# Two elementwise steps of a graph-network kernel change engines: a sum goes to GpSimd, a product goes to ScalarE

## The chip, the cores and the metric

The kernel runs on one core of one Trainium2 chip. The metric is the device time of one execution in microseconds (us); of several runs the median counts. Five engines work side by side, each through its own list of instructions in the order written, and they meet at semaphores: TensorE (PE in the profile: matmuls and transposes; PEld is its weight load), VectorE (DVE), ScalarE (ACT), GpSimd (POOL) and SyncE (SP, which here only issues DMA transfers).

## The reference

There are 32 independent graphs. Each has x, 256 nodes by 256 features, and adj, 256 by 256 with mostly zeros. Per graph, with H = (adj != 0):

```
hyper(x, W, b):  xw = x @ W.T
                 Dn = 1/(H @ adj[0]),  Be = 1/(number of nodes in each hyperedge)   (0 where the sum is 0)
                 m  = Be * (H.T @ xw);   return Dn * (H @ m) + b
h  = layer_norm(relu(hyper(x, W1, b1))) * gamma + beta          # 512 wide
y  = hyper(h, W2, b2) + x
x1 = layernorm(x + y)                                           # = layernorm(2x + Dn*(...) + b2)
gcn: A = max(H, I); norm = A / sqrt(deg_i * deg_j)
out = layernorm(x1 + tanh(norm @ (x1 @ W) + b))
```

## The kernel before

All matrix products are made nearly to fp32 precision from fp32r operands: every operand is split into a high part and a low remainder (names ending in hi and lo), and a product is the sum of two or three matmuls. So almost every intermediate needs one instruction for its high part, mostly on ScalarE, and one subtraction for its low part, on VectorE or GpSimd.

Per graph g the order is this. The mask of adj is made on VectorE (clear_h, tile Hb), transposed by a DMA (turn_h) and widened on ScalarE, which also counts (widen_h, tile HT). GpSimd turns the counts into Be and splits it into Behi and Belo (invert_counts, low_be). The scaled incidence HB = Be * HT is kept as HBhi (ScalarE, scale_hb, two instructions) and HBlo = HT * Belo (GpSimd, low_hb, one instruction). TensorE forms S = H Be H.T from HT, HBhi and HBlo (form_s); S is split (Shi, Slo). Then u = x.T S (form_u), split to uhi and ulo; r = u.T W1.T (form_r); z = Dn * r + b1 on VectorE (bias_z, in two halves); v = relu(z) on ScalarE; the transpose of v (turn_v), split into vhi (ScalarE, high_v) and vlo (VectorE, split_v); hw = v G scaled by v's own statistics (form_w, bias_hw), where G is W2 times gamma with its mean taken off and bW_b the bias from beta; hw is split (hwhi on ScalarE, hwlo on GpSimd); y = Dn * (S hw) + xb on VectorE (form_y, sum_y), where xb = 2x + b2 was made before on VectorE (sum_xb). The statistics of y go to GpSimd, which makes scale and shift (y_scale: rs_y, nb_y); ScalarE makes x1 (norm_y). The second layer follows: xd, z, a, tanh, the residual res on GpSimd, its statistics, and out_t on ScalarE.

The 32 graphs run as a software pipeline. The lists are written out by hand: each engine has a slot(t, k) with steps of several graphs (t+4 for loads, t+3 for masks and HB, t+1 for z, t for hw, t-1 for y, t-3 for the output). Slots 1 to 5 are written out, the next are a loop unrolled by four, the last are written out again, then comes a drain by halves. What precedes slot 1 is a fill, also written out: there, the first graphs' steps stand one by one in the list of each engine, with the setup of the weights between them. Nothing plans or reorders: an instruction that waits holds up all that is behind it on its engine. For the steps touched here the places are:

- Fill, ScalarE: ... relu(0), high_s(1), scale_hb(2), high_v(0,0), high_v(0,1), high_u(1), widen_h(3), high_x(3), scale_hb(3), w_high, hwhi(0), relu(1) ...
- Fill, GpSimd: ... low_x(2), invert_counts(2), power_scalars(1), v_scale(0), mask_dn(1), low_be(2), low_hb(2), high_wc(3), invert_counts(3), low_hw(0), low_w, then the slots. power_scalars(1) makes sc and waits for VectorE's scalars of graph 1.
- Fill, TensorE: ... turn_v(0), form_u(1), form_w(0), form_r(1), form_s(2), form_y(0), turn_v(1), form_u(2), form_w(1), form_s(3), then the slots. form_w(g) waits for both vlo of graph g.
- Slot, GpSimd: low_be(t+2), low_hb(t+2), y_scale(t-1), v_scale(t), power_scalars(t+1), ..., low_hw(t), low_x(t+2), residual(t-2), o_scale(t-3), invert_counts(t+3).
- Slot, ScalarE: xdhi, hwhi, Shi, tanh, relu, zhi, relu, widen_h, vhi twice, xhi, scale_hb(t+3), uhi, norm_o(t-3) (tile out_t), norm_y(t) (tile x1).
- SP loads w, diagonal and x of graph t+4 once sum_xb of graph t has read x (semaphore v_xb), behind it the transpose of graph t+3.

Of the kernel before, what the change touches and what calls it, by code (L numbers as in the profile page):

```python
# [38 lines left out]
def bass_resnorm_graph_layers(nc, x, adj, W1, b1, gamma, beta, W2, b2, W, b, out):  # L39
# [43 lines left out]
    with ctx:  # L83
# [3 lines left out]
        def sem(name):  # L87
# [5 lines left out]
        tiny = sb("tiny", [P, CT])  # L93
        eps = sb("eps", [P, CT])
        minus = sb("minus", [P, CT])
# [94 lines left out]

        a_ht, a_hb, a_s, a_u, a_x = (
            sem(n) for n in ("ht_ready", "hb_hi", "s_hi", "u_hi", "x_hi"))
        a_relu0, a_relu1, a_v0, a_v1, a_w = (
# [11 lines left out]
            sem(n) for n in ("o_stats", "hw_biased", "y_summed", "xd_lo", "z_lo"))  # L205
        v_a, v_xb = (
            sem(n) for n in ("agg_biased", "xb_ready"))
# [3 lines left out]
        g_behi, g_belo, g_wc, g_hb, g_sc = (  # L211
            sem(n) for n in ("be_hi", "be_lo", "w_hi", "hb_lo", "scalars_powered"))
        g_dn, g_x, g_rv, g_w, g_ry = (
# [19 lines left out]
        def _(sp):  # L233
# [30 lines left out]
            def slot(t, k):  # L264
                if live(t, 4):
                    g, j = t + 4, k
                    if not isinstance(t, int):
                        sp.wait_ge(v_h, t + 4)
                    elif live(g, -4):
                        sp.wait_ge(v_h, g - 3)  # L270
                    load_adj(g, j)
                if live(t, 4):
                    g, j = t + 4, k
                    if live(g, -4):
                        sp.wait_ge(v_xb, g - 3)
# [36 lines left out]
            load_adj(4, 0)  # L312
            sp.wait_ge(v_xb, 1)
            load_wd(4, 0)
# [10 lines left out]
        def _(pool):  # L325
# [5 lines left out]
            nc.gpsimd.memset(tiny[:], TINY).then_inc(s_id, 1)  # L331
            nc.gpsimd.memset(eps[:], EPS).then_inc(s_id, 1)
            nc.gpsimd.memset(minus[:], -1.0).then_inc(s_id, 1)

# [4 lines left out]
                                    pattern=[[-1, P]], channel_multiplier=1).then_inc(s_id, 1)  # L339
            pool.wait_ge(s_id, 10)  # L340
            nc.gpsimd.tensor_copy(ident_bf[:], ident[:]).then_inc(s_id, 1)

            def y_scale(g, j2):
                pool.wait_ge(v_agy, g + 1)
                nc.gpsimd.tensor_tensor(ve_y[:, j2], ag_y[:, j2, :, 1], eps[:], ALU.add).then_inc(g_ey, 1)
# [29 lines left out]

            def low_hb(g, j, j2):
                pool.wait_ge(g_belo, g + 1)
                nc.gpsimd.tensor_tensor(HBlo[:, j2, :, 0:C], HT[:, j].bitcast(F32),  # L378
                                        Belo[:, j2].unsqueeze(2).to_broadcast([P, CT, C]), ALU.mult).then_inc(g_hb, 1)

# [32 lines left out]
            def slot(t, k):  # L413
                if live(t, 2):
                    low_be(t + 2, (k + 2) % 4, k % 2)
                    low_hb(t + 2, (k + 2) % 4, k % 2)
                if live(t, -1):
# [17 lines left out]
                if live(t, 3):  # L435
                    invert_counts(t + 3, (k + 1) % 2)

            high_wc(0, 0, 0)
            invert_counts(0, 0)
            low_be(0, 0, 0)  # L440
            low_hb(0, 0, 0)
            low_x(0, 0, 0)
# [37 lines left out]
        def _(act):  # L480
# [98 lines left out]
            def slot(t, k):  # L579
# [99 lines left out]
        def _(dve):  # L679
            def products(m, vec, total, spread):  # L680
# [153 lines left out]
            def slot(t, k):  # L834
# [114 lines left out]
            for c in range(CT):  # L949
# [79 lines left out]
        def _(pe):  # L1029
# [269 lines left out]
```

## Time and profile before

Three runs took 445.47, 446.10 and 446.21 us, median 446.1. The profiled execution took 446.33 us; its span, from the first to the last instruction, is 444.5 us.

| engine | busy us | share of the span | instructions |
|---|---|---|---|
| TensorE | 423.2 | 95% | 3130 |
| VectorE | 412.7 | 93% | 1087 |
| ScalarE | 326.6 | 73% | 705 |
| GpSimd | 373.1 | 84% | 708 |

The shares are averages over a fill of some 42 us, a loop and a drain of some 24 us. The chain that ended last is put down to TensorE for 86%, VectorE 8%, ScalarE 2%, DMA 1%, GpSimd 1%. A busy TensorE is not one at its peak; a gap in its row is what to look for. In rows of the timeline the first number is the start in us, the second the length, and the bracket says how long the engine had sat idle before it and for whom; consecutive instructions of one kind are one row (x2).

### The profile page before, as it was taken

The numbers are of one execution on the slowest core, as the hardware profiler recorded it, in microseconds if no ns is written. First come the engines' busy times: TensorE is split into PE (matmuls) and PEld (weight loads), VectorE is DVE, ScalarE is ACT, GpSimd is POOL, SyncE is SP. The second block draws the span as 40 slices with busy tenths as digits, with TensorE's granted clock in tenths as the row PEclk, the third lists the DMA queues.
The fourth block names the chain that finished last, engine by engine and source line by source line (L and its number), as shares of the span: only waits on it lengthen the run. The fifth ranks groups of instructions, "written<-read, shape, count | busy, mean of one in ns | idle before, by whom it ended". The sixth has DMA issues, their size and how long they took to land.

```text
span 444.5 us, 9721 instructions
## 1 busy us (share of the span) xinstructions
PE 423.2 (95%) x3130; PEld 401.0 (90%) x3130; DVE 412.7 (93%) x1087; ACT 326.6 (73%) x705; POOL 373.1 (84%) x708
## 2 busy tenths in 40 slices
PE   6779999999999999999999999999999999999982
PEld 2768999999999999999999999999999999999981
DVE  3668999999999999999999999999999999999986
ACT  3565776788787877887778778877887788775733
POOL 3665678998999999999899999999999989996643
PEclk9989999999999999999999999999999999999998
DMA  7231222321223333312233333222333432100002
GB/s 225 60 96 49 61 61 59 85 50 43 70 70 83 83 83 83 83 50 53 63 83 83 83 83 83 51 56 59 83 83 83 100 89 54 29 19 24 28 21 94
DMA packets 61262, 31.05 MB, mean 70 GB/s; under 512 B 35379, under 2 KB 60979, under 8 KB 61238
## 3 DMA queue, kind: packets, MB, share of 16 engines
q1 hardware_dynamic: 60944, 30.49, 26.9%
q8 instruction: 12, 0.20, 0.2%
q10 hardware_dynamic: 294, 0.27, 0.2%
q14 instruction: 12, 0.10, 0.1%
HBM read 18.42 MB, written 8.39 MB: 60 GB/s over the span
## 4 chain that ended last, share of the span: by engine, by line
PE 86%; DVE 8%; ACT 2%; DMA 1%; issue 1%; POOL 1%; SPq 0%; POOLq 0%; DVEq 0%
PE ps L1035 78%; PE ps L1146 6%; DMA adj_t<-in_adj_dram 1%; PE ps L1056 1%; DVE z L747 1%; PE ps L1163 1%; DVE Hb L720 1%; DVE xdlo L830 1%; DVE vlo L788 1%; DVE y L776 1%; PE ps L1072 0%; DVE a_pre L823 0%; DVE zlo L769 0%; DVE Slo L752 0%; SPq L261 0%
## 5 line engine op out<-in xcount | busy, mean ns | idle before, releaser
L395 POOL TENSOR_TENSOR hwlo<-hw,hwhi 128x512 fp32r<-128x512 f32 x31 | 46.6, 1502 | 14.2 <-ACT hwhi L585 12.1
L521 ACT ACTIVATE v<-z 128x512 f32<-128x512 f32 x64 | 40.5, 633 | 19.6 <-DVE z L747 19.6
L747 DVE SCALAR_TENSOR_TENSOR z<-ps,Dn,b_b 128x512 f32<-128x512 f32 x64 | 47.9, 748 | 7.2 <-PE ps L1035 2.0
L399 POOL TENSOR_TENSOR xlo<-x_t,xhi 128x512 fp32r<-128x512 f32 x32 | 42.5, 1328 | 6.5 <-ACT xhi L536 6.5
L360 POOL TENSOR_TENSOR res<-x,th 128x512 f32<-128x512 f32 x31 | 40.6, 1309 | 5.5 <-ACT th L557 5.5
L1035 PE MATMUL ps<-W1hi,uhi 128*128 128x512 f32 x128 | 40.0, 393 | 2.4 <-DVE W1lo L691 2.4
L575 ACT ACTIVATE x<-y,nb_y,rs_y 128x256 f32<-128x256 f32 x60 | 32.8, 594 | 11.8 <-POOL nb_y L350 11.7
L788 DVE TENSOR_TENSOR vlo<-ps,vhi 128x512 fp32r<-128x512 f32 x64 | 40.6, 674 | 0.1
L1035 PE MATMUL ps<-Ghi,vhi 128*128 128x256 f32 x248 | 39.6, 282 | 0.8 <-DVE vlo L788 0.8
L1035 PE MATMUL ps<-W1lo,uhi 128*128 128x512 f32 x128 | 39.9, 393 | 0.0
L1035 PE MATMUL ps<-W1hi,ulo 128*128 128x512 f32 x128 | 39.8, 392 | 0.0
L1035 PE MATMUL ps<-Glo,vhi 128*128 128x256 f32 x248 | 39.7, 282 | 0.0
L1035 PE MATMUL ps<-Ghi,vlo 128*128 128x256 f32 x248 | 39.6, 282 | 0.0
L1146 PE MATMUL ps<-ident,v 128*128 128x128 f32 x256 | 33.5, 274 | 3.0 <-ACT v L521 3.0
L531 ACT CAST vhi<-ps 128x512 fp32r<-128x512 f32 x64 | 34.4, 590 | 2.4 <-PE ps L1146 2.4
L378 POOL TENSOR_TENSOR HBlo<-HT,Belo 128x512 fp32r<-128x512 f32 x32 | 33.3, 1041 | 2.5
L541 ACT ACTIVATE HBhi<-HT,Behi 128x256 fp32r<-128x256 f32 x64 | 29.2, 504 | 8.3 <-POOL Behi L407 8.3
L561 ACT CAST zhi<-ps 128x512 fp32r<-128x512 f32 x31 | 18.2, 587 | 23.3 <-PE ps L1035 22.9
L1035 PEld LDWEIGHTS ps<-Ghi,vhi 128*128 128x128 f32 x248 | 34.0, 191 | 1.0 <-DVE vlo L788 1.0
L547 ACT CAST uhi<-ps 128x512 fp32r<-128x512 f32 x32 | 18.8, 588 | 21.7 <-PE ps L1035 21.7
L383 POOL TENSOR_TENSOR sc<-sc_in,half_pow 128x4 f32<-128x4 f32 x32 | 32.2, 1007 | 3.0 <-DVE sc_in L735 3.0
L568 ACT ACTIVATE out_t<-res,nb_o,rs_o 128x256 f32<-128x256 f32 x60 | 32.9, 598 | 1.6 <-POOL nb_o L369 1.6
(179 smaller groups left out, 1525.1 us busy)
## 6 DMA issues: line engine op xcount, KB each, us to landing
adj_t<-in_adj_dram SPq DMA_DIRECT2D x32, 256.0 KB, 2.9
x_t<-in_x_dram SPq DMA_DIRECT2D x32, 256.0 KB, 3.1
out_dram<-out_t SPq DMA_DIRECT2D x30, 256.0 KB, 2.4
wd_t<-in_adj_dram SPq DMA_DIRECT2D x64, 1.0 KB, 2.4
z<-in_L_gnn_W_dram SPq DMA_DIRECT2D x2, 512.0 KB, 5.9
HTb<-Hb SPq DMA_TRANSPOSE x30, 3.1
Wn<-in_L_gnn_W_dram SPq DMA_DIRECT2D x1, 256.0 KB, 3.8
b_b<-in_L_gnn_b_dram SPq DMA_DIRECT2D x1, 128.0 KB, 3.5
```

The costliest lines, as they stand in the source:

```text
L360: nc.gpsimd.tensor_tensor(res[:, j2], x1[:, j], th[:, j2], ALU.add).then_inc(g_res, 1)
L378: nc.gpsimd.tensor_tensor(HBlo[:, j2, :, 0:C], HT[:, j].bitcast(F32), Belo[:, j2].unsqueeze(2).to_broadcast([P, CT, C]), ALU.mult).then_in ...
L395: nc.gpsimd.tensor_tensor(hwlo[:, j2], hw[:, j2], hwhi[:, j2].bitcast(F32), ALU.subtract).then_inc(g_w, 1)
L399: nc.gpsimd.tensor_tensor(xlo[:, j2], x_t[:, j], xhi[:, j2].bitcast(F32), ALU.subtract).then_inc(g_x, 1)
L521: nc.scalar.activation(v[:, j2, half], z[:, j2, half], ACT.Relu).then_inc((a_relu0, a_relu1)[half], 1)
L531: nc.scalar.copy(vhi[:, j2, 2 * half:2 * half + 2].rearrange("p t c -> p (t c)"), ps[:, V_BANK[half]]).then_inc((a_v0, a_v1)[half], 1)
L568: last = nc.scalar.activation(out_t[:, j2, c], res[:, j2, c], ACT.Identity, bias=nb_o[:, j2, c:c + 1], scale=rs_o[:, j2, c:c + 1])
L575: last = nc.scalar.activation(x1[:, j, c], y[:, j2, c], ACT.Identity, bias=nb_y[:, j2, c:c + 1], scale=rs_y[:, j2, c:c + 1])
L747: nc.vector.scalar_tensor_tensor(z[:, j2, half], ps[:, R_BANK[half], 0:DH], Dn[:, j, half:half + 1], b1_b[:], ALU.mult, ALU.add).then_inc( ...
L788: nc.vector.tensor_tensor(vlo[:, j2, 2 * half:2 * half + 2].rearrange("p t c -> p (t c)"), ps[:, V_BANK[half]], vhi[:, j2, 2 * half:2 * ha ...
L1035: last = nc.tensor.matmul(out_ap, left(q), right(q), start=(n == 0), stop=(n == total - 1))
L1146: last = nc.tensor.transpose(ps[:, V_BANK[half], h * C + c * P:h * C + (c + 1) * P], v[:, j2, c, q:q + P], ident[:])
```

## The change

The sum xb moves from VectorE to GpSimd. As GpSimd has no instruction here that doubles x and adds in one, y is kept at half scale: xb = x + b2/2 in place of 2x + b2; G and its bias are halved by the immediate 0.5 in the products that make them; b2 is halved once on ScalarE; and the epsilon of y's norm becomes a quarter, so that x1 is the same. VectorE's y now waits for GpSimd's sum, and SP's loads do. In return, the product HBlo moves from GpSimd to ScalarE, as two instructions, one per half. The core of the diff:

```diff
 (SP, fill and slot)
-                        sp.wait_ge(v_xb, g - 3)
+                        sp.wait_ge(g_xb, g - 3)
                     load_wd(g, j)
 (GpSimd)
-            def low_hb(g, j, j2):
-                pool.wait_ge(g_belo, g + 1)
-                nc.gpsimd.tensor_tensor(HBlo[:, j2, :, 0:C], HT[:, j].bitcast(F32),
-                                        Belo[:, j2].unsqueeze(2).to_broadcast([P, CT, C]), ALU.mult).then_inc(g_hb, 1)
+            def sum_xb(g, j, j2):
+                if live(g, -2):
+                    pool.wait_ge(v_y, g - 1)
+                nc.gpsimd.tensor_tensor(xb[:, j2], x_t[:, j], b2_2, ALU.add).then_inc(g_xb, 1)
             def slot(t, k):
-                if live(t, 2):
-                    low_be(t + 2, (k + 2) % 4, k % 2)
-                    low_hb(t + 2, (k + 2) % 4, k % 2)
+                if live(t, 0):
+                    sum_xb(t, k, k % 2)
                 if live(t, -1):
                     y_scale(t - 1, (k + 1) % 2)
...
                     invert_counts(t + 3, (k + 1) % 2)
+                    low_be(t + 3, (k + 3) % 4, (k + 1) % 2)
 (GpSimd, fill: the four low_hb go, and at its end)
             invert_counts(3, 1)
+            low_be(3, 3, 1)
             low_hw(0, 0)
             low_w()
+            pool.wait_ge(b2_half, 1)
+            sum_xb(0, 0, 0)
             run_slots(pool, slot, 1, LG - 1)
+            sum_xb(LG, LJ, LJ2)
             v_scale(LG, LJ2)
 (ScalarE)
                 nc.scalar.copy(Whi[:], Wn[:]).then_inc(ww_hi, 1)
+                nc.scalar.activation(b2_b[:], b2_b[:], ACT.Copy, scale=0.5).then_inc(b2_half, 1)
+            def low_hb(g, j, j2):
+                act.wait_ge(g_belo, g + 1)
+                for e in range(CT):
+                    last = nc.scalar.activation(HBlo[:, j2, e, 0:C], HT[:, j, e].bitcast(F32), ACT.Copy,
+                                                scale=Belo[:, j2, e:e + 1])
+                last.then_inc(a_hl, 1)
 (ScalarE, slot: between norm_o and norm_y)
+                if live(t, 3):
+                    low_hb(t + 3, (k + 3) % 4, (k + 1) % 2)
 (ScalarE, fill: low_hb(g) directly behind each scale_hb(g), so for graph 2)
             scale_hb(2, 2, 0)
+            low_hb(2, 2, 0)
             high_v(0, 0, 0)
             high_v(0, 0, 1)
 (VectorE)
             def sum_y(g, j, j2):
                 dve.wait_ge(p_y, g + 1)
+                dve.wait_ge(g_xb, g + 1)
-            def sum_xb(g, j, j2):
-                nc.vector.scalar_tensor_tensor(xb[:, j2], x_t[:, j], 2.0, b2_2, ALU.mult, ALU.add).then_inc(v_xb, 1)
 (VectorE: sum_xb also leaves the slot, the fill and the slot of the last graph but one)
 (TensorE, form_s)
-                pe.wait_ge(g_hb, g + 1)
+                pe.wait_ge(a_hl, g + 1)
```

## Rows read from the trace of the kernel before

**Rows 1.** Stretches: length, busy us and instructions per engine, granted TensorE clock, DMA.
```profile
10.20:26.80 16.60, 11.22 (x66) 10.24 (x65) 10.52 (x20) 9.16 (x22) 9.29 (x16) 1.00 0.36 95
...
28.20:30.70 2.50, 2.50 (x13) 2.50 (x14) 1.83 (x6) 0.78 (x2) 2.29 (x6) 0.53 0.32 98
...
42.40:420.90 378.50, 378.43 (x2860) 362.83 (x2860) 369.11 (x975) 296.82 (x639) 341.45 (x637) 1.00 0.26 66
```

**Rows 2.** What TensorE waited for: us in total, times, longest us.
```profile
PE ps L1146 <- ACT v L521: 3.0, 1, 3.0
PE ps L1035 <- DVE W1lo L691: 2.4, 1, 2.4
...
PE ps L1035 <- DVE vlo L788: 0.8, 1, 0.8
...
PE ps L1163 <- DVE vlo L788: 0.2, 1, 0.2
```

**Rows 3.** Timeline of ScalarE in the fill.
```profile
27.11 0.91 ACT L541 ACTIVATE HBhi<-HT,Behi 128x256 fp32r<-128x256 f32 x2
27.92 1.06 ACT L531 CAST vhi<-ps 128x512 fp32r<-128x512 f32 x2
30.92 0.58 ACT L547 CAST uhi<-ps 128x512 fp32r<-128x512 f32 x1 [1.94 <-PE ps L1035]
...
33.96 0.91 ACT L541 ACTIVATE HBhi<-HT,Behi 128x256 fp32r<-128x256 f32 x2 [1.14 <-POOL Behi L407]
...
35.29 0.62 ACT L640 CAST hwhi<-hw 128x512 fp32r<-128x512 f32 x1
```

**Rows 4.** Timeline of GpSimd in the fill.
```profile
28.33 1.01 POOL L383 TENSOR_TENSOR sc<-sc_in,half_pow 128x4 f32<-128x4 f32 x1 [1.82 <-DVE sc_in L735]
...
30.54 0.19 POOL L374 TENSOR_TENSOR Belo<-Be,Behi 128x2 f32<-128x2 f32 x1
...
35.98 1.29 POOL L395 TENSOR_TENSOR hwlo<-hw,hwhi 128x512 fp32r<-128x512 f32 x1 [2.05 <-ACT hwhi L640]
```

**Rows 5.** Timeline of TensorE and VectorE around form_w(0) and form_w(1).
```profile
28.53 1.29 DVE L788 TENSOR_TENSOR vlo<-ps,vhi 128x512 fp32r<-128x512 f32 x2
...
30.68 1.05 PE L1035 MATMUL ps<-Ghi,vhi 128*128 128x256 f32 x4
...
34.02 0.62 PE L1035 MATMUL ps<-W1hi,uhi 128*128 128x512 f32 x2
...
34.29 0.87 DVE L759 SCALAR_TENSOR_TENSOR hw<-ps,rs_v,bW_b 128x256 f32<-128x256 f32 x2 [1.47 <-issue]
...
39.51 0.87 DVE L776 SCALAR_TENSOR_TENSOR y<-ps,Dn,xb 128x256 f32<-128x256 f32 x2
...
42.47 0.74 PE L1035 MATMUL ps<-Ghi,vhi 128*128 128x256 f32 x4 [0.83 <-DVE vlo L788]
...
45.43 0.41 PE L1035 MATMUL ps<-HBhi,HT 128*128 128x258 f32 x2
```

**Rows 6.** Groups of instructions: busy us, mean ns of one, idle before.
```profile
L802 DVE SCALAR_TENSOR_TENSOR xb<-x_t,b_b 128x512 f32<-128x512 f32 x32 | 24.6, 769 | 0.0
...
L360 POOL TENSOR_TENSOR res<-x,th 128x512 f32<-128x512 f32 x31 | 40.6, 1309 | 5.5 <-ACT th L557 5.5
...
L378 POOL TENSOR_TENSOR HBlo<-HT,Belo 128x512 fp32r<-128x512 f32 x32 | 33.3, 1041 | 2.5
```

**Rows 7.** Timeline of ScalarE in one slot of the loop.
```profile
385.84 1.10 ACT L568 ACTIVATE out_t<-res,nb_o,rs_o 128x256 f32<-128x256 f32 x2
387.35 1.09 ACT L575 ACTIVATE x<-y,nb_y,rs_y 128x256 f32<-128x256 f32 x2 [0.41 <-POOL nb_y L350]
...
392.89 0.59 ACT L561 CAST zhi<-ps 128x512 fp32r<-128x512 f32 x1 [0.91 <-PE ps L1035]
```

**Rows 8.** Timeline of VectorE: one instruction pair in two slots.
```profile
389.57 0.87 DVE L830 SCALAR_TENSOR_TENSOR xdlo<-x,sc,xdhi 128x256 fp32r<-128x256 f32 x2
...
402.22 1.92 DVE L830 SCALAR_TENSOR_TENSOR xdlo<-x,sc,xdhi 128x256 fp32r<-128x256 f32 x2
```

More of the change, by code:

```diff
@@ L93, in bass_resnorm_graph_layers @@
         tiny = sb("tiny", [P, CT])
-        eps = sb("eps", [P, CT])
+        eps, eps_y = sb("eps", [P, CT]), sb("eps_y", [P, CT])
         minus = sb("minus", [P, CT])
@@ L189, in bass_resnorm_graph_layers @@
         p_a = sem("agg_in_psum")
-        a_ht, a_hb, a_s, a_u, a_x = (
-            sem(n) for n in ("ht_ready", "hb_hi", "s_hi", "u_hi", "x_hi"))
+        a_ht, a_hb, a_hl, a_s, a_u, a_x = (
+            sem(n) for n in ("ht_ready", "hb_hi", "hb_lo", "s_hi", "u_hi", "x_hi"))
         a_relu0, a_relu1, a_v0, a_v1, a_w = (
@@ L205, in bass_resnorm_graph_layers @@
             sem(n) for n in ("o_stats", "hw_biased", "y_summed", "xd_lo", "z_lo"))
-        v_a, v_xb = (
+        v_a, g_xb = (
             sem(n) for n in ("agg_biased", "xb_ready"))
@@ L210, in bass_resnorm_graph_layers @@
             sem(n) for n in ("v_var_eps", "y_var_eps", "o_var_eps", "cnt_guarded", "be_inverse"))
-        g_behi, g_belo, g_wc, g_hb, g_sc = (
-            sem(n) for n in ("be_hi", "be_lo", "w_hi", "hb_lo", "scalars_powered"))
+        g_behi, g_belo, g_wc, g_sc, b2_half = (
+            sem(n) for n in ("be_hi", "be_lo", "w_hi", "scalars_powered", "b2_halved"))
         g_dn, g_x, g_rv, g_w, g_ry = (
@@ L312, in _ @@
             load_adj(4, 0)
-            sp.wait_ge(v_xb, 1)
+            sp.wait_ge(g_xb, 1)
             load_wd(4, 0)
@@ L332, in _ @@
             nc.gpsimd.memset(eps[:], EPS).then_inc(s_id, 1)
+            nc.gpsimd.memset(eps_y[:], EPS / 4).then_inc(s_id, 1)
             nc.gpsimd.memset(minus[:], -1.0).then_inc(s_id, 1)
@@ L339, in _ @@
                                     pattern=[[-1, P]], channel_multiplier=1).then_inc(s_id, 1)
-            pool.wait_ge(s_id, 10)
+            pool.wait_ge(s_id, 11)
             nc.gpsimd.tensor_copy(ident_bf[:], ident[:]).then_inc(s_id, 1)
@@ L344, in y_scale @@
                 pool.wait_ge(v_agy, g + 1)
-                nc.gpsimd.tensor_tensor(ve_y[:, j2], ag_y[:, j2, :, 1], eps[:], ALU.add).then_inc(g_ey, 1)
+                nc.gpsimd.tensor_tensor(ve_y[:, j2], ag_y[:, j2, :, 1], eps_y[:], ALU.add).then_inc(g_ey, 1)
                 nc.gpsimd.tensor_tensor(nm_y[:, j2], ag_y[:, j2, :, 0], minus[:], ALU.mult)
@@ L440, in _ @@
             low_be(0, 0, 0)
-            low_hb(0, 0, 0)
             low_x(0, 0, 0)
@@ L448, in _ @@
             low_be(1, 1, 1)
-            low_hb(1, 1, 1)
             high_wc(2, 2, 0)
@@ L456, in _ @@
             low_be(2, 2, 0)
-            low_hb(2, 2, 0)
             high_wc(3, 3, 1)
             invert_counts(3, 1)
+            low_be(3, 3, 1)
             low_hw(0, 0)
             low_w()
+            pool.wait_ge(b2_half, 1)
+            sum_xb(0, 0, 0)
             run_slots(pool, slot, 1, LG - 1)
+            sum_xb(LG, LJ, LJ2)
             v_scale(LG, LJ2)
             pool.wait_ge(v_agy, LG)
-            nc.gpsimd.tensor_tensor(ve_y[:, 1 - LJ2], ag_y[:, 1 - LJ2, :, 1], eps[:], ALU.add).then_inc(g_ey, 1)
+            nc.gpsimd.tensor_tensor(ve_y[:, 1 - LJ2], ag_y[:, 1 - LJ2, :, 1], eps_y[:], ALU.add).then_inc(g_ey, 1)
             pool.wait_ge(g_ey, LG)
@@ L615, in _ @@
             scale_hb(0, 0, 0)
+            low_hb(0, 0, 0)
             copy_b1()
@@ L625, in _ @@
             scale_hb(1, 1, 1)
+            low_hb(1, 1, 1)
             high_x(2, 2, 0)
@@ L637, in _ @@
             scale_hb(3, 3, 1)
+            low_hb(3, 3, 1)
             w_high()
@@ L684, in products @@
                 for o in range(DT):
-                    last = nc.vector.scalar_tensor_tensor(m[:, o], W2n[:, o], 1.0, vec, ALU.mult, ALU.mult,
+                    last = nc.vector.scalar_tensor_tensor(m[:, o], W2n[:, o], 0.5, vec, ALU.mult, ALU.mult,
                                                           accum_out=total[:, o:o + 1])
@@ L703, in spread_b @@
                 dve.wait_ge(gb_n, 2)
-                dve.wait_ge(s_id, 11)
+                dve.wait_ge(s_id, 12)
                 for o in range(DT):
@@ L853, in slot @@
                 if live(t, 0):
-                    sum_xb(t, k, k % 2)
-                if live(t, 0):
                     dve.wait_ge(v_bnv0, t + 1)
@@ L876, in slot @@
                     low_s(t + 2, (k + 2) % 4)
-                if once_at(t, LG - 1):
-                    sum_xb(LG, LJ, LJ2)
                 if live(t, -3):
@@ L917, in _ @@
             dve.wait_ge(s_wb, 3 * 16)
-            sum_xb(0, 0, 0)
             dve.wait_ge(bw_in, 1)
@@ L963, in _ @@
                                            xdhi[:, 1 - LJ2, 1].bitcast(F32), ALU.mult, ALU.subtract).then_inc(v_xd, 1)
+            dve.wait_ge(g_xb, LG + 1)
             for c in range(CT):
@@ L975, in _ @@
             dve.wait_ge(agy_last, 2)
-            nc.vector.tensor_scalar(ve_y[:, LJ2], ag_y[:, LJ2, :, 1], EPS, None, ALU.add).then_inc(ve_last, 1)
+            nc.vector.tensor_scalar(ve_y[:, LJ2], ag_y[:, LJ2, :, 1], EPS / 4, None, ALU.add).then_inc(ve_last, 1)
             split_z(LG - 1, 1 - LJ2)
@@ L1043, in wait_constants @@
             def wait_constants():
-                pe.wait_ge(s_id, 11)
+                pe.wait_ge(s_id, 12)
             def turn_first_h(g):
@@ L1186, in slot @@
                     form_s(t + 1, (k + 1) % 4, (k + 1) % 2)
-            pe.wait_ge(s_id, 11)
+            pe.wait_ge(s_id, 12)
             turn_first_h(0)
```

## The prediction

> **What bounds the kernel now.** I read the table of stretches first [rows 1]. From 42.40 to 420.90 us TensorE is busy 378.43 of 378.50 us at granted clock 1.00. VectorE, with 369.11, is the next fullest; ScalarE has 296.82 and GpSimd 341.45. Busy time alone proves no bound, so the second view is what TensorE waited for [rows 2]: all its long waits lie in the fill (3.0 us for v, 2.4 us for W1lo, 0.8 us for vlo) or in the drain (0.2 us for vlo of the last graph). In the loop it waits for nothing. Third is the chain of waits: it runs through VectorE and ScalarE, with TensorE between, until the fill is over, then through TensorE alone, then mostly through VectorE in the drain. So the time is: when TensorE's unbroken stream begins (42.47 us [rows 5]), plus a loop of fixed length, plus the drain. The profiled execution took 446.33 us for a span of 444.5 us, so 1.83 us lie around it; the three timed runs have a median of 446.1 us, 0.23 us less. I sum against 446.33 and take 0.23 off at the end.
>
> **Part 1, the sum of x and b2 leaves VectorE.** 32 instructions of 769 ns, 24.6 us, go [rows 6]. In the loop they lie beside a saturated TensorE: worth nothing. In the fill there is one; behind it VectorE waits for form_w(0) before it can make hw: nothing. In the drain two of them stand in the chain of waits, so at most 2 x 0.77 = 1.54 us could come back, and at least nothing. But TensorE, too, runs almost without a pause there; it waits only 0.2 us for vlo of the last graph [rows 2]. Once that is gone, TensorE itself is late next. I take -0.2 us.
>
> **Part 2, the sum arrives on GpSimd, the product HBlo leaves it.** This trace has no GpSimd add of a full operand and a repeated row. Its nearest rows are the add res, 1309 ns, and the product HBlo, 1041 ns, which has one repeated operand [rows 6]. A plain 128x512 add is closer to res: 1.31 us, with 1.04 as the lower end. Per slot GpSimd gains at most 0.27 us of work, 8 us over the loop, against 37 us free there [rows 1]. It is off the path: 0.
> SP's loads of the next w, diagonal and x now wait for GpSimd's sum. In the loop that sum stands at the head of GpSimd's slot, a whole slot before y needs it. In the fill it moves some 10 us later (part 4), and with it wd and x of graph 4 and, queued behind them on SP, adj of graph 5 and the next transpose. Graph 4's x is first read in ScalarE's first slot, behind two relus of graph 2, whose matmuls come after form_w(1) at 42.47: that many microseconds hide the loads, and without them a late load would cost what it is late.
>
> **Part 3, the product HBlo arrives on ScalarE.** Two more ACTIVATEs per graph of the kind of the HBhi pair, which holds ScalarE for 27.92 - 27.11 = 0.81 us [rows 3].
> In the loop they stand between out_t and x1. out_t began at 385.84 and is 1.10 us long, 1.0 before the next can start (pairs overlap the next instruction by 0.1, as HBhi's 0.91 against 0.81). So HBlo runs 386.84 to 387.65, and x1 begins then, not at 387.35, where it began after waiting 0.41 us for nb_y [rows 7]. All behind it is 0.3 us later, until zhi, before which ScalarE sat idle 0.91 us for TensorE [rows 7]. That swallows it. VectorE's xdlo follows xdhi and is 0.3 us later too; one such pair took 1.92 us instead of 0.87, and TensorE did not wait even then [rows 2, 8]. So 0; where a slot had no such cover, up to 0.3 us.
> In the fill the place decides. HBlo of graphs 0 and 1 falls where ScalarE waits anyway. HBlo of graph 2 is put ahead of the two vhi of graph 0, and it needs Belo of graph 2. GpSimd makes that at 30.54, done at 30.73, behind sc of graph 1, which waits for VectorE's scalars and begins at 28.33, and behind v_scale(0) [rows 4]. The change leaves this order on GpSimd as it is. ScalarE would have begun vhi at 27.92 [rows 3]; now it stands still until 30.76, works 0.81 us, and begins vhi at 31.57. Queued behind on ScalarE: both vhi, uhi, HT of graph 3, xhi, HBhi, Whi, hwhi. Who waits: vlo. It began 0.61 us after vhi, at 28.53, and took 1.29 us; now 32.18 to 33.47. TensorE's form_w(0) needs both vlo. It began at 30.68 [rows 5], right behind form_u(1), and would now begin at 33.50: **+2.82 us**, after some 2.6 us of idling. GpSimd without HBlo and VectorE without xb don't help: both wait here.
> The clock. form_u(1) ran at a granted 0.53, mostly at 1.2 GHz, after the idle of 3.0 us for v; the stretch with the idle of 2.4 us for W1lo shows 1.00, 2.4 GHz [rows 1, 2]. form_w(0), begun at the low level, took 34.02 - 30.68 = 3.34 us; form_w(1), at full clock, 45.43 - 42.47 = 2.96 us [rows 5]; all its 24 matmuls at the low pace of 13 in 2.50 us [rows 1] would take 4.6 us. The new idle lies between the two seen. I take the middle, 3.8 us: **+0.45**, from -0.38 to +1.26.
> What follows is serial with form_w(0): form_r(1), z, relu, Shi, Slo, y, vlo, form_w(1), which waits 0.8 us for that vlo [rows 2, 5]. The shift is passed on whole.
>
> **Part 4, the new wait of y for the sum.** In the loop nothing, as said. In the fill the sum stands on GpSimd behind hwlo(0) and Wlo, and hwlo(0) behind ScalarE's hwhi(0). ScalarE: uhi began at 30.92 and HBhi at 33.96, 3.04 later; the two vhi hold it from 31.57 for 0.96 us, so uhi at 32.53, HBhi at 35.57. From HBhi to hwhi it took 1.33 us [rows 3]; with HBlo of graph 3 (0.81) and the halving of b2 (some 0.4, like one of the HBhi pair) hwhi could begin at 38.1. hw could be there 0.27 + 0.87 us behind form_w(0) [rows 5], at 33.50 + 3.8 + 1.14 = 38.45: that is later. hwlo followed 0.69 us after hwhi's start [rows 3, 4]: 39.15. It, Wlo and the sum, 1.3 us each, end at 43.05. y of graph 0 began at 39.51 [rows 5] and would be ready 2.82 + 0.45 later, at 42.78. It waits **+0.3** us; 0.75 us at full clock (38.1 then sets hwhi, 42.7 the sum, 41.95 the y), none if the sum takes 1.04. Queued behind y on VectorE: the scalars, the statistics of y and vlo(1), for which TensorE waits.
>
> **Other edits.** One more small memset ahead of GpSimd's constants (TensorE waits longer for adj there), other immediates, a quarter epsilon: 0.
>
> **Sum.** 2.82 + 0.45 + 0.3 - 0.2 = +3.37 us: 449.7 in a profiled execution, **449.5 us** as the median of runs.
>
> **A rule against the loop's zero.** One xdlo pair of VectorE, with two operands from SBUF, was 1.05 us longer than another [rows 8]. The Trainium skill, SBUF — State Buffer, section Who interferes with whom, says that a VectorE instruction with two SBUF inputs and a GpSimd instruction that reads SBUF exclude each other: whichever begins first blocks the other. By that rule the new sum may hold up VectorE's HT, xdlo or Hb; the trace agrees as far as that one slot goes. Its time is the second rival's.
>
> **Rivals.**
> *The fill hides the product, and the drain pays (faster).* If Belo of graph 2 were out by about 27.9, HBlo would cost 0.81 us, and the 0.86 us between vlo's end (29.82) and form_w(0) (30.68) would cover that [rows 5]. For it: GpSimd loses two HBlo of 1.04 us before that point. Against it: sc at 28.33 followed 1.82 us of idling [rows 4], so earlier work there moves nothing. If the drain then gives back both xb, 1.54 us: 444.6 us. If it gives 0.2 us: 445.9, no change.
> *GpSimd's sum holds VectorE (much slower).* If each slot's sum blocks VectorE for its whole 1.31 us, against 0.77 saved, VectorE loses 0.54 us per slot; it has 378.5 - 369.1 = 9.4 us free over some 30 slots, 0.31 each [rows 1]. The rest, 0.23 x 30 = 6.9 us, would come on top: 456.4 us. For it: VectorE is the fullest engine behind TensorE. Against it: the stretched slot cost TensorE nothing, and where the sum now stands VectorE mostly reads PSUM (vlo) or one tile (statistics).
>
> **Chances.** Forecast 0.82, second rival 0.06, hidden without a gain 0.07, hidden with one 0.05. Range of the likeliest: low 2.82 - 0.38 + 0 - 0.77 = +1.67 (the drain giving one whole xb), 447.8; high 2.82 + 1.26 + 0.75 = +4.83, 450.9, and 0.9 us toward the second rival: 451.8. A measurement of this kernel tells about 0.2% (0.9 us) from no change. Faster 0.05, same 0.07, slower 0.88.
>
> **What would show it.** ScalarE idle about 2.7 us before HBlo of graph 2, released by GpSimd's Belo; TensorE idle over 2 us before form_w(0), released by vlo; y of graph 0 waiting for GpSimd; the unbroken stream beginning at about 46 us, not 42.5; slots as long as before; a drain some 0.2 us shorter. Wrong if form_w(0) begins by 31 us, or if TensorE waits in the loop.

## The result, and the profile after

The changed kernel took 449.56 us (median of four runs, 448.66 to 450.68), the kernel before 445.79 us beside it (445.43 to 446.21). The ratio is 1.0086, 95% interval 1.0059 to 1.0112: slower by 3.8 us, where 449.5 us was forecast. The profiled execution was the longest of the four, 450.68 us with a span of 448.9 us: 4.4 us more than the span of the profiled execution before. The rows below are of that one, and their sum is made against those 4.4 us.

The table of stretches of the kernel after, with the columns of [rows 1]:

```profile
10.20:26.80 16.60, 11.66 (x66) 10.70 (x67) 9.93 (x18) 10.27 (x25) 8.09 (x15) 0.96 0.38 99
...
33.50:38.00 4.50, 4.50 (x22) 4.50 (x23) 0.58 (x1) 3.14 (x9) 1.44 (x5) 0.50 0.00 0
...
45.50:424.00 378.50, 377.27 (x2856) 361.88 (x2855) 359.16 (x947) 313.86 (x694) 329.94 (x639) 1.00 0.27 67
```

The last row answers to the loop of [rows 1]. TensorE is as full as before (the 1.2 us that it lacks lie ahead of 47.7 us), VectorE is 10 us less busy, ScalarE 17 us more, and GpSimd, with the sum in place of the product, 12 us less. That is not the sum's doing: its 32 instructions take 41.6 us where the product's took 33.3. Small instructions of GpSimd have become shorter: ve_y from 538 ns to 345 on average, nm_y from 329 to 192, Dn from 342 to 219. The loop is bound as it was. The middle row is new: 4.5 us of unbroken matmuls at a granted clock of 0.50, 1.2 GHz. What TensorE waited for in the kernel after:

```profile
PE ps L1045 <- DVE vlo L805: 3.5, 2, 2.3
PE ps L1156 <- ACT v L524: 2.9, 1, 2.9
PE ps L1045 <- DVE W1lo L707: 2.0, 1, 2.0
```

Against [rows 2] the wait for vlo has grown from one of 0.8 us to two, 2.3 and 1.2 us. The wait for the last graph's vlo in the drain (0.2 us) is gone. ScalarE in the fill of the kernel after, beside [rows 3]:

```profile
26.78 0.91 ACT L544 ACTIVATE HBhi<-HT,Behi 128x256 fp32r<-128x256 f32 x2
30.45 0.91 ACT L551 ACTIVATE HBlo<-HT,Belo 128x256 fp32r<-128x256 f32 x2 [2.75 <-POOL Belo L375]
31.26 1.05 ACT L534 CAST vhi<-ps 128x512 fp32r<-128x512 f32 x2
...
39.87 0.62 ACT L656 CAST hwhi<-hw 128x512 fp32r<-128x512 f32 x1 [2.38 <-DVE hw L775]
```

ScalarE stands 2.75 us before HBlo of graph 2, and both vhi of graph 0 stand behind it. GpSimd in the same stretch, beside [rows 4], shows why: Belo comes behind sc, which waits for VectorE as before.

```profile
28.00 1.01 POOL L384 TENSOR_TENSOR sc<-sc_in,half_pow 128x4 f32<-128x4 f32 x1 [1.81 <-DVE sc_in L751]
...
30.22 0.20 POOL L375 TENSOR_TENSOR Belo<-Be,Behi 128x2 f32<-128x2 f32 x1
...
40.57 1.30 POOL L396 TENSOR_TENSOR hwlo<-hw,hwhi 128x512 fp32r<-128x512 f32 x1 [5.22 <-ACT hwhi L656]
41.82 1.30 POOL L412 TENSOR_TENSOR Wlo<-Wn,Whi 128x512 fp32r<-128x512 f32 x1
43.08 2.79 POOL L380 TENSOR_TENSOR xb<-x_t,b_b 128x512 f32<-128x512 f32 x2
```

The timeline of VectorE and TensorE around form_w(0) and form_w(1) in the kernel after, beside [rows 5]:

```profile
31.86 1.29 DVE L805 TENSOR_TENSOR vlo<-ps,vhi 128x512 fp32r<-128x512 f32 x2 [3.78 <-ACT vhi L534]
...
33.30 1.19 PE L1045 MATMUL ps<-Ghi,vhi 128*128 128x256 f32 x4 [2.30 <-DVE vlo L805]
...
38.55 0.90 PE L1045 MATMUL ps<-W1hi,uhi 128*128 128x512 f32 x2
...
44.72 0.88 DVE L793 SCALAR_TENSOR_TENSOR y<-ps,Dn,xb 128x256 f32<-128x256 f32 x2 [0.31 <-POOL xb L380]
...
47.70 0.73 PE L1045 MATMUL ps<-Ghi,vhi 128*128 128x256 f32 x4 [1.23 <-DVE vlo L805]
```

form_w(0) begins at 33.30 us, not 30.68, and its 24 matmuls take 5.25 us, not 3.34. The unbroken stream begins at 47.70 us, not 42.47. From there to the end of the span, which is read to 0.1 us, it is 401.20 us, before 402.03: 0.83 us shorter. So 5.23 - 0.83 = 4.40 us.

The 5.23 us are: the fill up to turn_v(0) 0.33 us earlier (26.47 against 26.80, by where a load landed); form_w(0) 2.95 us later against that; 1.91 us for its clock and 0.28 us for the clock of the matmuls of form_r(1) behind it (3.04 us from 38.55 to form_s(2), before 2.76); 0.40 us in the wait for vlo of graph 1. Together that is 5.21 us.

### The profile page after: what moved, and what is told of

Same layout as the page of the kernel before. It is cut to its first block, busy times and chain, and to the rows that moved or that the text cites. A ratio compares the mean times of both kernels' runs of the same rounds, so it can differ in the third digit from the quotient of the medians.

```text
span 448.9 us, 9788 instructions
## 1 busy us (share of the span) xinstructions
PE 425.9 (95%) x3130; PEld 404.2 (90%) x3130; DVE 400.7 (89%) x1055; ACT 348.2 (78%) x770; POOL 360.4 (80%) x709
## 4 chain that ended last, share of the span: by engine, by line
PE 89%; DVE 4%; POOL 2%; DMA 1%; ACT 1%; issue 1%; SPq 0%; POOLq 0%; DVEq 0%
PE ps L1045 80%; PE ps L1156 6%; DMA adj_t<-in_adj_dram 1%; PE ps L1066 1%; PE ps L1173 1%; DVE Hb L736 1%; DVE vlo L805 0%; PE ps L1082 0%; POOL xb L380 0%; SPq L261 0%; POOL hwlo L396 0%; POOL Wlo L412 0%; ACT out_t L578 0%; PE ps L1061 0%; POOL sc L384 0%
## 5 line engine op out<-in xcount | busy, mean ns | idle before, releaser
L396 POOL TENSOR_TENSOR hwlo<-hw,hwhi 128x512 fp32r<-128x512 f32 x31 | 45.3, 1461 | 33.8 <-ACT hwhi L595 28.6
L380 POOL TENSOR_TENSOR xb<-x_t,b_b 128x512 f32<-128x512 f32 x32 | 41.6, 1303 | 0.3
L775 DVE SCALAR_TENSOR_TENSOR hw<-ps,rs_v,bW_b 128x256 f32<-128x256 f32 x62 | 27.1, 479 | 9.5 <-PE ps L1045 8.3
L1045 PEld LDWEIGHTS ps<-Glo,vhi 128*128 128x128 f32 x248 | 34.6, 193 | 0.0
L1045 PEld LDWEIGHTS ps<-Ghi,vlo 128*128 128x128 f32 x248 | 34.5, 193 | 0.0
```

The source lines that it names most:

```text
L380: nc.gpsimd.tensor_tensor(xb[:, j2], x_t[:, j], b2_2, ALU.add).then_inc(g_xb, 1)
L396: nc.gpsimd.tensor_tensor(hwlo[:, j2], hw[:, j2], hwhi[:, j2].bitcast(F32), ALU.subtract).then_inc(g_w, 1)
L1045: last = nc.tensor.matmul(out_ap, left(q), right(q), start=(n == 0), stop=(n == total - 1))
```

## The experiments

Each was timed beside the kernel before on one chip; ratios are to that kernel.

**1. The product alone.** The kernel before, with this of the change and nothing else:

```diff
 (GpSimd: all low_hb go, low_be(3) at the fill's end)
 (ScalarE, fill: behind each scale_hb; slot: ahead of norm_y)
             scale_hb(2, 2, 0)
+            low_hb(2, 2, 0)
             high_v(0, 0, 0)
```

> Only the product HBlo is moved to ScalarE, at the places the change gives it; the sum stays on VectorE and y at full scale. Theory (the stall of ScalarE in the fill makes the loss): ScalarE stands 2.6 to 2.8 us before HBlo of graph 2, released by Belo; TensorE's form_w(0) begins 2.6 to 2.9 us later than before; its matmuls take 3.3 to 5.3 us (at 2.4 or 1.2 GHz granted); y of graph 0 waits for nothing on GpSimd; the loop and the drain give nothing back: 2.6 to 4.7 us above the kernel before, 448.4 to 450.5 us. Rival (the sum on GpSimd, its waits or what it holds up, makes the loss): within 0.9 us of the kernel before, 445 to 446.7 us.

449.57 us (448.57 to 450.55), before 445.50, ratio 1.0099 (1.008 to 1.0118). The product alone costs as much as the whole change. TensorE in its fill:

```profile
32.35 1.19 PE L1039 MATMUL ps<-Ghi,vhi 128*128 128x256 f32 x4 [3.79 <-DVE vlo L792]
...
36.64 0.62 PE L1039 MATMUL ps<-W1hi,uhi 128*128 128x512 f32 x2
...
45.09 0.74 PE L1039 MATMUL ps<-Ghi,vhi 128*128 128x256 f32 x4 [0.82 <-DVE vlo L792]
```

Here form_u(1) had run at 2.4 GHz and ended early, so the idle before form_w(0) is longer, 3.79 us. ScalarE's share of it, the wait for Belo, is 2.17 us, less than the 2.6 to 2.8 expected: Belo came 0.94 us earlier than in the change (29.28 against 30.22), and ScalarE, which stood 0.56 us for Behi before that, was free for HBlo only 0.36 us earlier. form_w(0) took 4.29 us: of its six groups of four, three ran at 1.2 GHz, the fourth at both levels, two at 2.4. The wait for vlo of graph 1 is 0.82 us, as in [rows 2]; without the sum nothing is added there. From the stream's start to the end it is 401.71 us.

**2. The sum alone.** The change with the product put back on GpSimd, at the head of the slot, ahead of the sum:

```diff
 (GpSimd, slot; the product leaves ScalarE)
+                if live(t, 2):
+                    low_be(t + 2, (k + 2) % 4, k % 2)
+                    low_hb(t + 2, (k + 2) % 4, k % 2)
                 if live(t, 0):
                     sum_xb(t, k, k % 2)
```

> The sum on GpSimd and the half scale stay, the product HBlo goes back to GpSimd. Theory (the product's place on ScalarE makes the loss, and its leaving makes the room the sum needs): ScalarE has no stall in the fill and form_w(0) begins within 0.4 us of 30.7; y of graph 0 still waits for the sum, 0.5 to 2 us; in the loop GpSimd then has 330 us and 32 products of 1.04 us, some 363 us of the 378.5 (estimate), and where it stays short of the slot TensorE waits for nothing: 446 to 448 us; where GpSimd's waits add to that and it becomes the bound, TensorE waits in the loop, up to 0.5 us in each of 30 slots: up to 462 us. Rival (the sum itself makes the loss, in the fill): 449 to 450 us with form_w(0) on time and no waits of TensorE in the loop.

461.92 us (461.55 to 462.12), ratio 1.0370 (1.0353 to 1.0387). The fill is fine: form_w(0) begins at 29.26 us (earlier than expected, as form_u(1) ran at 2.4 GHz), y waits 0.64 us, the stream begins at 41.91 us. The loss is in the loop, the upper end of the expectation. Groups of that kernel, columns as in [rows 6]:

```profile
L385 POOL TENSOR_TENSOR xb<-x_t,b_b 128x512 f32<-128x512 f32 x32 | 46.0, 1439 | 0.0
...
L379 POOL TENSOR_TENSOR HBlo<-HT,Belo 128x512 fp32r<-128x512 f32 x32 | 33.3, 1042 | 2.5
...
L587 ACT ACTIVATE x<-y,nb_y,rs_y 128x256 f32<-128x256 f32 x60 | 32.8, 594 | 53.8 <-POOL nb_y L351 53.8
```

GpSimd is full: from 106 us to the drain it waits 1.3 us in all, and from one product to the next it is 13.3 us in most slots (13.47 from 199.59 to 213.06), while TensorE's slot in the kernel after is 12.64 to 12.70 us (12.64 from 199.95 to 212.59). ScalarE waits 53.8 us for GpSimd's scalars, and the lateness reaches TensorE through xdlo, for which its weight loads wait (us in total, times, longest us):

```profile
PEld ps L1041 <- DVE xdlo L840: 15.2, 25, 0.8
```

Some 0.65 us in each of 25 slots is the loss. So with these places the product has to leave GpSimd for the sum to come; what is wrong is not that it left, but where it arrived.

**3. The one step moved back.** The change with HBlo of graph 2 behind vhi and uhi on ScalarE:

```diff
             scale_hb(2, 2, 0)
-            low_hb(2, 2, 0)
             high_v(0, 0, 0)
             high_v(0, 0, 1)
             high_u(1, 1)
+            low_hb(2, 2, 0)
```

> The change with one thing moved: on ScalarE HBlo of graph 2 stands behind vhi and uhi of graph 0 and no longer ahead of them. Theory: vhi begins at 27.6 to 28.0 us, TensorE's idle before form_w(0) is under 0.5 us, form_w(0) takes about 3.3 us; y of graph 0 now waits about 1.4 us for the sum, which the order on ScalarE and GpSimd sets; the stream begins at 43.6 to 44.2 us where it began at about 47.7: 2.5 to 3.3 us less than the change, 446.3 to 447.2 us. Rival (the loss lies in the loop or the drain, in what the sum holds up): within 0.9 us of the change, 448.7 to 450.5 us.

447.00 us (446.63 to 448.00), ratio 1.0039 (1.0025 to 1.0054): 2.6 us less than the change by the medians, 2.1 by the ratios, whose intervals do not overlap. TensorE in its fill:

```profile
29.87 0.71 PE L1045 MATMUL ps<-Ghi,vhi 128*128 128x256 f32 x4
...
38.18 0.51 PE L1045 MATMUL ps<-hwhi,Shi 128*128 128x256 f32 x2 [1.51 <-POOL hwlo L396]
...
43.87 0.74 PE L1045 MATMUL ps<-Ghi,vhi 128*128 128x256 f32 x4 [1.69 <-DVE vlo L805]
```

form_w(0) waits for nothing and runs at full clock, and the stream begins at 43.87 us, in the range expected. What is left of the loss is the next thing in the chain: HBlo of graph 3 and the halving of b2 stand ahead of hwhi on ScalarE, TensorE waits 1.51 us for hwlo, and y waits 1.88 us for the sum, which stands behind hwlo.

**4. The idle filled.** The change with matmuls in TensorE's 2.3 us idle, whose products nothing reads:

```diff
             pe.wait_ge(gg_lo, 1)
+            for _ in range(12):
+                nc.tensor.matmul(ps[:, A_BANK, 0:D], Ghi[:, 0, 0:P], Ghi[:, 0], start=True, stop=True)
             form_w(0, 0)
```

> The change with 12 matmuls added on TensorE between form_u(1) and form_w(0), whose products nothing reads, so that TensorE has work in its 2.3 us idle. Theory (the idle itself costs form_w(0) its clock): ScalarE's stall and vlo stay where they are; form_w(0) begins at about 33.3 us as in the change, but takes 3.0 to 3.4 us at a granted clock near 1.00 and not 5.25 us at 0.50: 1 to 1.9 us less than the change, 447.7 to 448.7 us. Rival (the low clock there does not come from the idle): form_w(0) stays at 0.50 and 5.25 us, and the time stays within 0.9 us of the change or is longer by what the added matmuls push form_w(0) back.

448.50 us (447.51 to 449.26), ratio 1.0066 (1.0043 to 1.0090); 1.1 us less than the change by the medians, 2.25 by the two profiled executions; the intervals of the two ratios overlap, so what follows rests on the traces. TensorE, in a fill that came to turn_v(0) at 26.61 us:

```profile
30.93 2.39 PE L1223 MATMUL ps<-Ghi 128*128 128x256 f32 x12
33.34 0.75 PE L1045 MATMUL ps<-Ghi,vhi 128*128 128x256 f32 x4
...
36.33 0.63 PE L1045 MATMUL ps<-W1hi,uhi 128*128 128x512 f32 x2
...
45.36 0.74 PE L1045 MATMUL ps<-Ghi,vhi 128*128 128x256 f32 x4 [1.40 <-DVE vlo L805]
```

The stall is where it was (form_w(0) at 33.34), and form_w(0) takes 2.99 us. The stream begins 2.34 us earlier than in the change with the same stall. So the idle, after an earlier one of 2.9 us that had already brought the clock to 1.2 GHz (granted 0.50 from 28.1 to 30.7 us in the change), kept it there; the clock is a cost of its own.

**5. The fill in another order.** On top of experiment 3:

```diff
 (ScalarE)
             low_hb(1, 1, 1)
+            w_high()
             high_x(2, 2, 0)
 ...
             scale_hb(3, 3, 1)
-            low_hb(3, 3, 1)
-            w_high()
             act.wait_ge(v_w, 1)
             nc.scalar.copy(hwhi[:, 0], hw[:, 0]).then_inc(a_w, 1)
             relu(1, 1, 1)
+            low_hb(3, 3, 1)
 (GpSimd)
             high_wc(2, 2, 0)
+            low_w()
+            pool.wait_ge(b2_half, 1)
+            sum_xb(0, 0, 0)
             low_x(2, 2, 0)
 ... (the three lines leave the fill's end)
```

> The change with its fill put in another order. ScalarE: HBlo of graph 2 behind vhi and uhi of graph 0; Whi and the halving of b2 ahead of xhi of graph 2, where it idled 2.8 us; HBlo of graph 3 behind hwhi and the first relu of graph 1. GpSimd: Wlo and the first sum ahead of xlo of graph 2, where it idled 4.8 us. Theory (all of the loss is the order in the fill, and the rest of the change gives 0.7 to 0.8 us back behind it): TensorE waits under 0.2 us for hwlo, y does not wait for the sum, the stream begins at 41.2 us with form_u(1) at 2.4 GHz or 42.4 us with it at 1.2 GHz, and what follows is 0.7 to 0.8 us shorter than before: 444.0 to 445.3 us, no slower than the kernel before (445.5) and 1.7 to 3.0 us less than with HBlo of graph 2 alone moved (447.0). Rival (the sum or the product costs something that the order does not cure): 446.5 us or more.

444.92 us (443.64 to 446.10, 11 runs), before 445.49 (29 runs), ratio 0.9988 (0.9977 to 0.9999): the loss is cured, and some 0.5 us are won. TensorE waits for neither hwlo nor the sum. In its profiled execution, the fastest of them, turn_v(0) begins at 25.43 and the stream at 40.52 us.

**6 and 7. The idles of the fill filled**, in the kernel before and in that of experiment 5:

```diff
             spread_beta()
+            pe.wait_ge(gg_lo, 1)
+            ... (8 matmuls that nothing reads)
             pe.wait_ge(w1_lo, 1)
 ...
             form_s(1, 1, 1)
+            ... (12 matmuls that nothing reads)
             turn_v(0, 0)
```

> The kernel before, with matmuls added on TensorE whose products nothing reads: 8 ahead of its wait for W1lo (idle 2.39 us in the trace of before) and 12 ahead of its wait for v (idle 2.98 us). Theory (idles of 2.6 us and more cost TensorE its clock, those of 1.2 to 2.4 us did not): both idles shrink to about 1.5 us, no stretch of the fill behind 17 us is at 1.2 GHz, form_u(1) and form_w(0) take 0.24 and 0.48 us per group where they took 0.43 and up to 0.85, and the stream begins at 41.2 to 41.5 us, not 42.47: 0.5 to 1.3 us less than before, 444.2 to 445.0 us. Rival (the low clock comes in any case): unchanged, 445.3 to 446 us, or longer by the added matmuls.

> The reordered fill and the added matmuls together. Theory: the two gains add, since the one is in the order of ScalarE and GpSimd and the other in TensorE's clock: the stream begins at 41.0 to 41.5 us in every run, and the time is 443.3 to 444.3 us, less than the kernel before by 1.2 to 2.2 us. Rival (both buy the same microsecond, that of a fill at full clock): no better than the better one of the two alone.

6: 445.61 us (444.96 to 446.89), ratio 1.0009 (0.9999 to 1.0019). No gain: a miss. In its trace both idles shrink (to 1.11 and 1.52 us) and the clock stays up, as the theory has it, but the stream begins at 41.78 us (41.2 to 41.5 expected), only 0.69 us earlier than in the trace of before:

```profile
26.56 1.09 PE L1146 MATMUL ps<-ident,v 128*128 128x128 f32 x8 [1.52 <-ACT v L521]
...
29.73 0.71 PE L1035 MATMUL ps<-Ghi,vhi 128*128 128x256 f32 x4
...
41.78 0.74 PE L1035 MATMUL ps<-Ghi,vhi 128*128 128x256 f32 x4 [0.97 <-DVE vlo L788]
```

But that trace of before (446.33 us) was one of the slower executions: 26 of the 29 beside this were under it. A low clock at 20 us also costs less than it looks: in experiments 2, 3 and 5 the matmuls behind the wait for W1lo ran in part at 1.2 GHz, the wait for v behind them shrank to 0.2 to 1.4 us, and form_w(0) ran at full clock. 7: 444.62 us (443.79 to 446.17), ratio 0.9986 (0.9974 to 0.9999), not to be told from experiment 5. The rival holds here, the two gains don't add.

**8 and 9. v made earlier.** Experiment 5 with the waits ahead of v taken out of VectorE's and ScalarE's lists (on GpSimd the scalars of graph 1 go ahead of xlo of graph 2, and hwlo ahead of the counts of graph 3; on ScalarE the steps of graph 3 go behind the relus of graph 1), and the same order in the kernel before:

```diff
 (VectorE)
-            clear_h(3, 3, 1)
             bias_z(0, 0, 0, 0)
 ...
             split_v(0, 0, 1)
+            clear_h(3, 3, 1)
 (ScalarE)
             w_high()
-            high_x(2, 2, 0)
-            widen_h(2, 2, 0)
             relu(0, 0, 1)
             relu(0, 0, 0)
             high_s(1, 1)
-            scale_hb(2, 2, 0)
+            high_x(2, 2, 0)
             high_v(0, 0, 0)
             high_v(0, 0, 1)
             high_u(1, 1)
+            widen_h(2, 2, 0)
+            scale_hb(2, 2, 0)
             low_hb(2, 2, 0)
 ...
```

> The reordered fill, and beyond it the wait for v is attacked: VectorE makes Hb of graph 3 (which waits for adj, and in most traces for GpSimd's xlo) behind vlo of graph 0, no longer between the two halves of z; ScalarE's two relus of graph 0 stand ahead of xhi and HT of graph 2; GpSimd's scalars and v_scale stand ahead of xlo of graph 2. Theory (what is left in the fill is the order in which v of graph 0 is made, 0.43 or 1.5 us for Hb and 1.2 to 3.0 us of waiting for v): turn_v begins at 24.0 to 24.8 us, not 25.4 to 26.8, TensorE has no idle of over 1.5 us between 20 us and form_w(0), and the stream begins at 39.0 to 40.3 us: 442.3 to 443.8 us, 1.7 to 3.2 us less than the kernel before (445.5). Rival (another wait takes its place: hwlo, Hb or the transpose of graph 3, moved later, or Behi of graph 2): 444.3 us or more, with a wait of TensorE over 1 us for one of these.

> The same order of the fill in the kernel before, where the product is still on GpSimd and the sum on VectorE. It tells what the change is worth once the fill no longer decides. Theory (the change itself gives back 0.7 to 0.8 us behind the fill): the stream begins within 0.3 us of where it does with the change, and the time is 0.5 to 0.9 us longer: 443.0 to 444.6 us. Rival (the change as such is worth nothing): the two are within 0.3 us.

8: 443.49 us (442.91 to 444.33), before 445.34, ratio 0.9966 (0.9953 to 0.9979). 9: 443.86 us (443.62 to 445.30), ratio 0.9980 (0.9970 to 0.9990). TensorE in 8, then in 9: turn_v(0), the stream's start, and form_w of the last graph, with which the drain begins.

```profile
24.26 1.09 PE L1156 MATMUL ps<-ident,v 128*128 128x128 f32 x8 [0.54 <-ACT v L524]
...
39.88 0.74 PE L1045 MATMUL ps<-Ghi,vhi 128*128 128x256 f32 x4 [1.13 <-DVE vlo L805]
...
417.85 0.33 PE L1173 MATMUL ps<-Ghi,vhi 128*128 128x256 f32 x1
```

```profile
24.28 1.09 PE L1146 MATMUL ps<-ident,v 128*128 128x128 f32 x8 [0.55 <-ACT v L521]
...
39.90 0.73 PE L1035 MATMUL ps<-Ghi,vhi 128*128 128x256 f32 x4 [1.11 <-DVE vlo L788]
...
418.75 0.39 PE L1163 MATMUL ps<-Ghi,vhi 128*128 128x256 f32 x1 [0.19 <-DVE vlo L788]
```

With the stream begun at the same time, the two profiled executions (442.93 and 443.86 us) show what the change is worth by itself: 0.88 us until the drain, of which the gap before its first matmul is 0.35 (the wait of 0.19 and the restart behind it), and 0.53 us in pieces of at most 0.08 us over the slots of the loop. By the medians the gap is 0.37 us, at the edge between theory and rival, and the intervals of the two ratios overlap: both kernels' runs fall into two groups some 1.2 us apart, with five of 12 in the upper one in 9 and three of six in 8. Group against group the gap is 0.8 us in both (medians 442.93 and 443.73, 444.16 and 444.97), as the theory has it.

**10. Both.** Experiment 8 with the 8 matmuls of experiment 6 ahead of the wait for W1lo.

> The early relus with 8 matmuls added ahead of TensorE's wait for W1lo (idle 2.29 us in that trace), whose products nothing reads. The runs of the early relus came in two groups, 442.9 to 443.0 us at a mean granted clock of 0.996 to 0.997, and 444.0 to 444.3 us at 0.989 to 0.991. Theory (the second group is that idle taking the clock to 1.2 GHz, which the wait for v no longer hides): one group is left, at a mean clock of 0.995 or more, and the median is 442.8 to 443.1 us. Rival (the groups come from elsewhere, such as where a load lands): both groups stay, with a median of 443.0 to 444.2 us.

442.96 us (442.78 to 444.32), before 445.67, ratio 0.9943 (0.9925 to 0.9960): the best of all, 2.5 us under the kernel before by its ratio. One of six runs is still in the upper group (444.32 us at 0.990), against three of six without these matmuls: that this idle divides the groups is likely, but so few runs do not show it.

## Why the prediction was right

**What bounds the kernel**: as said. In all kernels but that of experiment 2, the time is the start of the stream plus a fixed rest.

**Part 3, the stall (+2.82)**: measured 2.95. With the fill's 0.33 us taken off, vhi was due at 31.24 (31.26), vlo at 31.85 (31.86), form_w(0) at 33.17 (33.30). Experiment 1 shows that the product's place does it, experiment 3 that moving that one step takes it away.

**Part 3, the clock (+0.45)**: the term that was mis-sized; in the profiled execution it is 1.91 us on form_w(0) and 0.28 us on what follows. It was put midway between 2.96 and 4.6 us, with 4.6 as the slowest pace seen. form_w(0) took 5.25 us, beyond that bound, which came of a misreading: the 13 matmuls in the stretch of 2.50 us [rows 1] are the 12 of form_u(1) and the first of form_w(0), which begins at 30.68 us.

```profile
28.16 0.59 PE L1035 MATMUL ps<-Shi,xhi 128*128 128x256 f32 x2 [0.27 <-issue]
```

So 12 took 2.52 us, 0.210 each, and 24 at that pace take 5.0 us; the stretch was also mixed (granted 0.53), and at 0.50 form_w(0) took 0.219 us a matmul on average. The term also varies between executions: 2.99 us for the same matmuls in experiment 4, where TensorE had work, 4.29 in experiment 1, 5.25 here. The four runs of the changed kernel go by their mean granted clock: 450.68 us at 0.981, then 449.94, 449.19, and 448.66 at 0.990.

**Part 4, y behind the sum (+0.3)**: 0.31 us, and 0.40 us in TensorE's wait. The chain was as foretold: hw sets hwhi, then hwlo, Wlo, the sum.

**Parts 1 and 2, the rest (-0.2)**: 0.83 us, just beyond the -0.77 taken into the range. From the stream's start to the end of the span all seven traces with the whole change and the whole loop at TensorE's pace (after, experiments 3, 4, 5, 7, 8, 10) have 401.2 to 401.3 us, the three with none of it 401.9 to 402.2, and the product alone 401.7. Two pieces make the difference, and each has its own cause. The first is the drain: from form_w of graph 30 to that of graph 31, the last, it is 10.64 to 10.66 us in the three and with the product alone, and 10.30 to 10.32 in the seven. So the sum's leaving VectorE gave 0.35 us there, not 0.2: the wait for the last vlo went, and the restart behind it.

The second is the loop, costed at 0. From form_w(1) to form_w(30) it is 368.0 to 368.2 us in the three, 367.6 to 367.8 in the seven and with the product alone: by that one trace it is the product's leaving GpSimd that gave some 0.4 us. The prediction had read that TensorE does not wait even behind a long xdlo pair. In the table of waits it does not, but turn_v then comes late. Here is one such slot of the kernel before: a row of VectorE and one of ScalarE, then two steps of the chain of waits, turn_v of that slot and turn_v of the next (start, length):

```profile
97.67 1.99 DVE L830 SCALAR_TENSOR_TENSOR xdlo<-x,sc,xdhi 128x256 fp32r<-128x256 f32 x2
101.61 0.63 ACT L521 ACTIVATE v<-z 128x512 f32<-128x512 f32 x1
```

```profile
102.41 0.98 PE ps L1146 x8
115.21 0.87 PE ps L1146 x8
```

The pair holds up z and v; v ends only at 102.24 us (101.61 + 0.63), and turn_v is 0.11 us longer in the chain (0.98 against 0.87). In the loop of the kernel before six xdlo pairs took 1.9 to 2.0 us, four of them behind the first three slots; with the product on ScalarE two or three did, all in the first three slots. What stretches a pair, no run here takes apart. The sum took 1303 ns, as priced (1.31 us). The later loads of graph 4 cost nothing: behind 47.7 us no engine waits for a DMA.

So two terms were off, the clock by some 1.7 us too little and the rest by 0.6 us too little, and they partly cancel. The profiled execution was 1 us above the forecast; that the median met it to 0.1 us is luck, as the clock's term moves the time by more than that from run to run.

**The rivals.** The fill did not hide the product. GpSimd's sum did hold VectorE, but at a point that costs nothing: in most slots it still runs when Hb begins, Hb's median goes from 414 to 555 ns, and the loop is shorter, not 6.9 us longer.

## What to carry to other kernels

When a step changes engines, look for the first place where its new list is short, the fill, and ask of each wait that comes with it what stands behind it there: one instruction put ahead of two that need nothing of it cost 2.6 us here, and moved behind them nothing. After curing one wait follow the chain to the next (hwlo, then the sum, then v). An idle of TensorE is dearer than its length where the matmuls behind it run at 1.2 GHz, but check with several runs, not one trace, that this is the common case.

## What the runs showed of the hardware

VectorE's mask Hb of graph 3 and GpSimd's xlo of graph 2 start within 0.06 us of each other in eight traces, and one of them then takes longer. In the kernel after, then in that of experiment 5:

```profile
23.54 1.27 POOL L400 TENSOR_TENSOR xlo<-x_t,xhi 128x512 fp32r<-128x512 f32 x1 [4.79 <-ACT xhi L539]
23.55 1.53 DVE L736 TENSOR_SCALAR Hb<-adj_t 128x512 bf16<-128x512 f32 x1 [1.47 <-DMA adj_t<-in_adj_dram]
```

```profile
23.48 1.57 POOL L400 TENSOR_TENSOR xlo<-x_t,xhi 128x512 fp32r<-128x512 f32 x1 [0.75 <-ACT xhi L539]
23.48 0.43 DVE L736 TENSOR_SCALAR Hb<-adj_t 128x512 bf16<-128x512 f32 x1 [1.26 <-DMA adj_t<-in_adj_dram]
```

Where xlo starts first, Hb lasts 1.53 us and ends 0.28 us after it; where Hb gets in first, it lasts 0.43 us and xlo 1.57. In the kernel before, with xlo 0.05 us ahead, Hb took 1.49 us. The second half of z, and so v, stands behind Hb, which moves turn_v(0) by some 0.6 to 1.3 us from one trace to another: 25.43 and 25.46 us where Hb went first (experiments 5 and 1), 26.09 to 26.80 where xlo did (before, after, experiments 2, 3, 4 and 7). In experiment 6 a late load kept Hb until xlo was done: it took 0.43 us, and turn_v(0) came at 26.56. Hb has one operand in SBUF; the prediction named it beside HT and xdlo under a rule for instructions with two. The Trainium skill, SBUF — State Buffer, section Who interferes with whom, says that a tensor_scalar can also run in a mode that takes what VectorE shares with GpSimd, and that whichever issues first holds it for its whole instruction; the durations agree with both halves, though no trace shows the mode itself. In experiment 8 Hb, put where xlo is no longer beside it, took 0.42 us.
